# Metaformer block with a routed expert layer: pack 1's row taps in turned partitions, and another order of the second half's work

**Profile.** One profiled execution on the slowest core, in us unless ns is written; L12 is line 12 of the kernel. 1 busy time (PEld: TensorE's weight loads), 2 busy tenths in 40 slices (PEclk: granted clock), 3 DMA queues, 4 the chain that ended last, 5 costly groups with the idle time before them and its releaser, 6 DMA issues.

```text
span 49.7 us, 1751 instructions
## 1 busy us (share of the span) xinstructions
PE 42.2 (85%) x690; PEld 33.2 (67%) x690; DVE 34.0 (68%) x118; ACT 17.1 (34%) x48; POOL 20.4 (41%) x47
## 2 busy tenths in 40 slices
PE   0799999997699999999995999999999099799600
PEld 0787479895467995849854867876875087599400
DVE  0203878979488999931469999879999901998500
ACT  4601655085230040315528043781992600200000
POOL 3790000000699970000000002887499998990000
PEclk9999999999999999999999999999999999999999
DMA  0585312223000000000000000000000000006051
GB/s 0 125 266 93 50 25 85 35 79 79 0 0 13 0 0 13 0 0 0 0 0 0 13 7 0 0 0 0 0 13 0 0 7 0 0 0 205 19 161 37
DMA packets 3541, 1.65 MB, mean 33 GB/s; under 512 B 2158, under 2 KB 3534, under 8 KB 3534
## 3 DMA queue, kind: packets, MB, share of 16 engines
q1 hardware_dynamic: 3486, 1.51, 11.7%
q10 hardware_dynamic: 48, 0.03, 0.2%
HBM read 1.02 MB, written 0.52 MB: 31 GB/s over the span
## 4 chain that ended last, share of the span: by engine, by line
PE 68%; DVE 15%; ACT 4%; issue 3%; POOL 3%; POOLq 0%; DVEq 0%
PE bank L897 12%; PE bank L847 11%; PE bank L999 9%; PE bank L1007 8%; PE bank L830 7%; PE bank L922 5%; PE bank L980 4%; PE bank L877 3%; PE bank L908 3%; PE bank L863 2%; PE bank L958 2%; POOL gated L373 2%; DVE gated L743 1%; DVE m_t L564 1%; ACT g_sb L436 1%
## 5 line engine op out<-in xcount | busy, mean ns | idle before, releaser
L373 POOL TENSOR_TENSOR gated<-p_copy,gater 128x512 f32<-128x512 f32 x9 | 9.2, 1047 | 1.3 <-ACT p_copy L477 1.1
L999 PE MATMUL bank<-ident,gated 128*128 128x128 f32 x52 | 6.4, 275 | 1.3 <-POOL gated L373 1.2
L999 PEld LDWEIGHTS bank<-ident,gated 128*128 128x128 f32 x52 | 5.7, 141 | 2.4 <-POOL gated L373 2.1
L346 POOL TENSOR_TENSOR q_sb<-xn,p_sb 128x240 f32<-128x240 f32 x4 | 2.8, 701 | 9.3 <-DVE z_tok L594 9.2
L897 PE MATMUL bank<-xn,m_t 32*32 32x240 f32 (+3 forms) x224 | 6.1, 353 | 0.5 <-DVE m_t L564 0.5
L980 PE MATMUL bank<-we,t 32*128 32x256 f32 x64 | 6.4, 404 | 0.0
L743 DVE TENSOR_TENSOR gated<-bank,gater 128x512 f32<-128x512 f32 x7 | 4.5, 684 | 2.6 <-PE bank L980 2.6
L379 POOL TENSOR_TENSOR gate<-mix,w1st 128x128 f32<-128x128 f32 x2 | 0.8, 412 | 12.5 <-DVE mix L731 12.5
L477 ACT ACTIVATE p_copy<-bank 128x512 f32<-128x512 f32 x9 | 4.9, 594 | 2.9 <-PE bank L980 2.9
L1007 PEld LDWEIGHTS bank<-ident 128*128 128x128 f32 x24 | 4.1, 246 | 2.6 <-POOL ident L324 1.5
L847 PE MATMUL bank<-z_tok,xn_tok 32*32 32x224 f32 (+3 forms) x256 | 5.6, 310 | 0.0
(11 more groups left out here) (106 smaller groups left out, 61.9 us busy)
## 6 DMA issues: line engine op xcount, KB each, us to landing
x_sb<-in_x_dram SPq DMA_DIRECT2D x2, 128.0 KB, 2.1
x_sb<-in_x_dram SPq DMA_DIRECT2D x1, 256.0 KB, 2.7
out_dram<-out_sb SPq DMA_DIRECT2D x2, 128.0 KB, 1.7
out_dram<-out_sb SPq DMA_DIRECT2D x2, 96.0 KB, 1.8
wr_sb<-in_L_ffn_expert_w_dram SPq DMA_DIRECT2D x4, 32.0 KB
p_sb<-in_L_conv_p_dram SPq DMA_DIRECT2D x1, 128.0 KB
w_sb<-in_L_conv_w_dram SPq DMA_DIRECT2D x1, 112.0 KB
w_sb<-in_L_conv_w_dram SPq DMA_DIRECT2D x1, 84.0 KB
```

The lines of the kernel that those rows point to most:

```text
L373: pool.tensor_tensor(unit_slot(unit), p_copy[:, k, :, :, :], unit_gates(unit), ALU.mult).then_inc(s_srp, 1)
L999: ins = pe.matmul(ps_y[g][:, col:col + TOK], part.rearrange("p n c -> p (n c)"), ident[:, :], start=first, stop=(tile == last_summed(g) an ...
```

**Old kernel.**

| what | value |
|---|---|
| time, median of 3 runs | 51.57 us (51.54 to 51.85) |
| the profiled execution: its own time, its span | 51.75 us, 49.7 us |
| granted TensorE clock over the span | 1.0 |
| PE, weight loads, DVE, ACT, POOL busy | 85%, 67%, 68%, 34%, 41% |
| chain that ended last: PE, DVE, ACT, issue, POOL | 68%, 15%, 4%, 3%, 3% |
| out store of 96 KB or 32 KB on SyncE's queue, issue to landing | 1.8 us, 1.7 us |
| load of x, 128 KB, issue to landing | 2.1 us |
| load of the experts' bias, 16 KB, issue to landing | 3.0 us |

**Task.**

```python
def conv(x):            # x is the input normalised over its channels
    xp = pad(x, rows by 6)
    t1 = stack([xp[:, :, 2*k:2*k+h, :] for k in range(7)], axis=2)
    t3 = p3 * (p2 * t1)
    t5 = roll(p4 * x, 1, axis=3)
    t6 = depthwise_conv(t5, w6)          # 3 row taps, 3 rows apart
    t7 = conv2d(x, w7)                   # 7 column taps, C -> 7C channels
    t8 = einsum('ncs,nks->nck', x, t3) / sqrt(s)
    t9 = einsum('nck,nks->ncs', t8, t7) / sqrt(7 * C)
    return t9 - t6
def ffn(t):             # t is the tokens, normalised
    probs = softmax(t @ router_w + router_b)
    top_p, top_i = top_k(probs, 2); top_p /= sum(top_p)
    out = einsum('bnd,edc->bnec', t, expert_w) + expert_b
    return weighted sum of the two chosen experts' out
x = x + conv(layernorm_over_channels(x))
t = tokens(x); t = t + ffn(layernorm(t))
```

**Change tried.** For half 0 the row taps of pack 1 are made in turned partitions from the start: x of packs 0 and 1 is loaded a second time into `x_res`, pack 1 turned, and pack 1's normalised `xn` is copied by two transfers into `xn_res`, which `rolled(1)` reads. VectorE then adds pack 1's `xt6` itself (`t_added(1)`); TensorE's turned identity product and ScalarE's copy are gone for pack 1 and stay for pack 3. `mixed_weights(1)` is cut in two, the first part ahead of `small_products(0)`, and VectorE's `m_turned(1)` moves ahead of `deviations2(0)`. On TensorE two images of pack 1's products come before `bias(0)`, all of pack 3's products before `expert_sum(0, 2)`, and `gates_turned(1)` before `expert_sum(0, 3)`. VectorE pairs both tiles of pack 3 instead of one, behind `finish(0)`.

```diff
@@ -39,7 +39,7 @@
     POOL_UNITS = [0, 1, 3, 4, 5, 6, 7, 8, 9]
     VECTOR_UNITS = [v for v in range(N) if v not in POOL_UNITS]
     SUM_ORDER = [0, 1, 2, 3, 4, 5, 6, 7]
-    PAIRED = {2 * SH: "gpsimd", 2 * SH + 1: "gpsimd", PACKS * SH - 1: "vector"}
+    PAIRED = {2 * SH: "gpsimd", 2 * SH + 1: "gpsimd", 3 * SH: "vector", 3 * SH + 1: "vector"}
     Y_ORDER = [0, 1, 2]
     G_SCALE = float(S) ** -0.5 * float(CK) ** -0.5
     EPS_C, EPS_T = 1e-6, 1e-5
@@ -63,6 +63,9 @@
         p2_sb = sb("p2_sb", [128, W])
         p4_sb = sb("p4_sb", [128, H, W])
         w6_sb = sb("w6_sb", [128, COLS6])
+
+        x_res = sb("x_res", [128, PH, S])
+        xn_res = sb("xn_res", [128, H, W])
         w7_sb = sb("w7_sb", [128, 2, C * TAPS])
         p3_sb = sb("p3_sb", [128, 2])
         wr_sb = sb("wr_sb", [128, EC + E])
@@ -178,6 +181,8 @@
         dx = [sem(f"dx{g}") for g in range(3)]
         d_p2, d_p4, d_w6, d_w7, d_p3, d_wr, d_rb, d_eb = (
             sem(n) for n in ("d_p2", "d_p4", "d_w6", "d_w7", "d_p3", "d_wr", "d_rb", "d_eb"))
+        d_res = [sem("d_res0"), sem("d_res1")]
+        d_xn = sem("d_xn")
         d_out = sem("d_out")
         zeroed_wr, zeroed_centre = (sem(n) for n in ("zeroed_wr", "zeroed_centre"))
         s_ident, s_blk, s_centre, s_rev, s_ebbd = (
@@ -189,7 +194,7 @@
         s_g, s_gsb, s_gtp, s_gts, s_q, s_m, s_mt, s_conv = (
             sem(n) for n in ("s_g", "s_gsb", "s_gtp", "s_gts", "s_q", "s_m", "s_mt", "s_conv"))
 
-        s_t1 = [sem("s_t1v"), sem("s_t1a")]
+        s_t1, s_t1a = sem("s_t1"), sem("s_t1a")
         s_gtv, s_zv = (sem(n) for n in ("s_gtv", "s_zv"))
         s_eps, s_w1r, s_srp, s_pcopy = (sem(n) for n in ("s_eps", "s_w1r", "s_srp", "s_pcopy"))
         s_sq2, s_ss2, s_small, s_ln2, s_y2, s_n2, s_e2, s_gate, s_gater, s_gtg, s_gtok = (
@@ -271,7 +276,10 @@
             return gated[:, p * SH:(p + 1) * SH, :, n, :]
 
         def wait_t1(engine, p):
-            engine.wait_ge(s_t1[p % PH], p // PH + 1)
+            if p < PACKS - 1:
+                engine.wait_ge(s_t1, p + 1)
+            else:
+                engine.wait_ge(s_t1a, 1)
 
         def group_of(p):
             return [g for g, (q, n) in enumerate(GROUPS) if q <= p < q + n][0]
@@ -307,6 +315,12 @@
                 sp.dma_start(w7_sb[0:KC[a], a, :], w7_v[ks[0]:ks[-1] + 1]).then_inc(d_w7, 16)
             sp.dma_start(rb_sb[:, :], router_b.partition_broadcast(128)).then_inc(d_rb, 16)
             sp.dma_start(eb_sb[:, :], expert_b.unsqueeze(0).broadcast_to([QUADS * QUADS, E, C])).then_inc(d_eb, 16)
+            sp.dma_start(x_res[:, 0, :], x_v[:, 0, :]).then_inc(d_res[0], 16)
+            sp.dma_start(x_res[C:128, 1, :], x_v[0:128 - C, 1, :]).then_inc(d_res[1], 16)
+            sp.dma_start(x_res[0:C, 1, :], x_v[128 - C:128, 1, :]).then_inc(d_res[1], 16)
+            sp.wait_ge(s_xn, 1)
+            sp.dma_start(xn_res[C:128, :, :], xn[0:128 - C, 1, :, :]).then_inc(d_xn, 16)
+            sp.dma_start(xn_res[0:C, :, :], xn[128 - C:128, 1, :, :]).then_inc(d_xn, 16)
             for k, g in enumerate(Y_ORDER):
                 p0, n = Y_GROUPS[g]
                 sp.wait_ge(s_outv, Y_ORDER.index(g) + 1)
@@ -342,10 +356,13 @@
                 pool.memset(rev[:, :, e:e + 1], float(E - e)).then_inc(s_rev, 1)
 
             def rolled(p):
-
-                pool.tensor_tensor(q_sb[:, p, :, 1:W], xn[:, p, :, 0:W - 1], p4_sb[:, :, 0:W - 1],
+                rows = xn[:, p, :, :]
+                if p == 1:
+                    pool.wait_ge(d_xn, 32)
+                    rows = xn_res[:, :, :]
+                pool.tensor_tensor(q_sb[:, p, :, 1:W], rows[:, :, 0:W - 1], p4_sb[:, :, 0:W - 1],
                                    ALU.mult).then_inc(s_q, 1)
-                pool.tensor_tensor(q_sb[:, p, :, 0:1], xn[:, p, :, W - 1:W], p4_sb[:, :, W - 1:W],
+                pool.tensor_tensor(q_sb[:, p, :, 0:1], rows[:, :, W - 1:W], p4_sb[:, :, W - 1:W],
                                    ALU.mult).then_inc(s_q, 1)
 
             def bias_weights():
@@ -443,10 +460,10 @@
                                ps_gt[1][0:KC[1], 0:PH * 128],
                                ACT.Copy, scale=p3_sb[0:KC[1], 1:2]).then_inc(s_gts, 1)
 
-            def second_pack(h):
-                p = h * PH + 1
+            def last_pack():
+                p = PACKS - 1
                 act.wait_ge(s_conv, p + 1)
-                act.activation(t1[:, p, :], ps_conv[p][:, 0:S], ACT.Copy).then_inc(s_t1[1], 1)
+                act.activation(t1[:, p, :], ps_conv[p][:, 0:S], ACT.Copy).then_inc(s_t1a, 1)
 
             def square2(p):
                 h, b = p // PH, p % PH
@@ -487,14 +504,13 @@
             gt_out(0)
             g_out(1)
             gt_out(1)
-            second_pack(0)
             square2(0)
             square2(1)
             rstd_start2(0)
             for unit in POOL_UNITS[:2]:
                 product_copy(unit)
             second_weight(0)
-            second_pack(1)
+            last_pack()
             square2(2)
             square2(3)
             gates_out(0)
@@ -580,7 +596,7 @@
                 acc = xt6[:, p0:p1, o0 * W:o1 * W]
                 ins = dve.scalar_tensor_tensor(
                     acc, q_sb[:, p0:p1, o0 + off:o1 + off, :].rearrange("p i y w -> p i (y w)"), w6_sb[:, j:j + 1],
-                    x_sb[:, p0:p1, :] if j == 1 else acc, ALU.mult, ALU.add)
+                    acc if j != 1 else x_res[:, :, :] if h == 0 else x_sb[:, p0:p1, :], ALU.mult, ALU.add)
                 ins.then_inc(s_xt6, 1)
 
             def row_step(h, step):
@@ -595,11 +611,10 @@
                                   p2_tok[:, :].rearrange("p (o c) -> p o c", o=1).broadcast_to([128, b1 - b0, C]),
                                   ALU.mult).then_inc(s_zv, 1)
 
-            def first_pack(h):
-                p = h * PH
-                dve.wait_ge(s_xt6, COLS6 * (h + 1))
+            def t_added(p):
+                dve.wait_ge(s_xt6, COLS6 * (p // PH + 1))
                 dve.wait_ge(s_conv, p + 1)
-                dve.tensor_tensor(t1[:, p, :], ps_conv[p][:, 0:S], xt6[:, p, :], ALU.add).then_inc(s_t1[0], 1)
+                dve.tensor_tensor(t1[:, p, :], ps_conv[p][:, 0:S], xt6[:, p, :], ALU.add).then_inc(s_t1, 1)
 
             def wide(ap):
                 return ap.rearrange("p (g o) -> p g o", o=1).broadcast_to([*ap.shape, E])
@@ -775,6 +790,8 @@
             gt_out(0)
             to_channels(1)
             dve.wait_ge(d_w6, 16)
+            dve.wait_ge(d_res[0], 16)
+            dve.wait_ge(d_res[1], 32)
             row_step(0, 0)
             m_turned(0)
             row_step(0, 1)
@@ -787,16 +804,17 @@
                     for f in (2 * h, 2 * h + 1):
                         step(f)
 
-            first_pack(0)
+            t_added(0)
+            t_added(1)
             square_sums2(0)
             square_sums2(1)
+            m_turned(1)
             deviations2(0)
             in_step(0, scaled_logits)
-            m_turned(1)
             in_step(0, logits, largest, below_largest, first_keys, first_key)
             in_step(0, first_choice, without_first, second_largest, second_equals, second_keys, second_key,
                     second_choice)
-            first_pack(1)
+            t_added(2)
             in_step(0, mixed_second)
             first_weights(0)
             in_step(0, mixed)
@@ -813,12 +831,11 @@
             in_step(1, mixed)
             scaled_weights(1)
             in_step(1, scaled_gates)
-            for unit in VECTOR_UNITS[1:-2]:
+            for unit in VECTOR_UNITS[1:]:
                 gate_products(unit)
             finish(0)
-            for unit in VECTOR_UNITS[-2:]:
-                gate_products(unit)
-            paired_sum(dve, "vector", PACKS * SH - 1)
+            paired_sum(dve, "vector", 3 * SH)
+            paired_sum(dve, "vector", 3 * SH + 1)
             finish(1)
             finish(2)
 
@@ -865,20 +882,21 @@
                                            ident2[:, back:back + 128])
                     ins.then_inc(s_gtp, 1)
 
-            def mixed_weights(h):
+            def mixed_weights(h, parts=range(2)):
                 pe.wait_ge(d_w7, 32)
                 if h == 0:
                     pe.wait_ge(s_wrc, QUADS + 1)
                 else:
                     pe.wait_ge(s_mt, h)
-                for a in range(2):
+                for a in parts:
                     pe.wait_ge((s_gtv, s_gts)[a], h + 1)
                     for i in range(PH):
                         ins = pe.matmul(ps_m[:, i * TAPS * C:(i + 1) * TAPS * C],
                                         gt_sb[0:KC[a], h, a, i, :, :].rearrange("m n c -> m (n c)"),
                                         w7_sb[0:KC[a], a, :],
                                         start=(a == 0 and i == 0), stop=(a == 1 and i == PH - 1))
-                ins.then_inc(s_m, 1)
+                if parts[-1] == 1:
+                    ins.then_inc(s_m, 1)
 
             def column_taps(h, steps=range(TAPS)):
 
```

(16 more changed lines are left out.)

**After the run.** The kernel now needs 2.2% more time.

The changed kernel takes 52.82 us (52.41 to 53.09), the kernel before took 51.67 us in the same comparison: a ratio of 1.022, with a 95% interval of 1.015 to 1.029. The change makes the kernel slower by 1.1 us, where a gain of about 1.1 us was forecast. The profiled execution was the fastest of the four, 52.41 us with a span of 50.5 us, and the granted clock stayed at 1.0, the 2.4 GHz level, as before.

The account below looks back on a forecast made before the run. The prediction took the chain over TensorE and VectorE as the bound, so half 1's start and TensorE's last work count. 51.57 us less 1.4 us gained plus 0.3 us lost gave 50.5 us, range 49.8 to 51.5 us.

Parts of the forecast that it names:

- a loss of 0.3 us for the transfers: Pack 1's rolled product and what follows slip some 0.6 us; VectorE's idle time takes up most; 0.3 us counted lost.
- The issues: On SyncE, busy until 10.5 us: three more loads at 0.45 us each and two copies, the last issued near 12.4 us.
- The landing: The last copy of pack 1's normalised input was to land near 14.3 us; its reader had started at 13.68 us.
- The slack: VectorE's 0.40 us of idle time before pack 0's sum was to take up most of the 0.6 us slip.
- the gain of 1.4 us: Both gains together, before the transfers' loss: half 1 starting earlier, about 0.6 us, and a shorter end, 0.8 us.
- The share of the first half of the change: Half 1's column taps start 0.9 us earlier, half 0's routing ends 0.5 us earlier, half 1's routing follows by about 0.6 us.
- The share of the end: At the kernel's end: fewer sums, a partly filled TensorE wait and the gates' turn without a wait, counted as 0.8 us.
- The four products that were dropped: Four fewer sums on TensorE at 0.11 us each take 0.44 us from the last 2.20 us.
- The 1.2 us in which TensorE waited for GpSimd: The 1.21 us wait before tile 2's sums was to be partly filled with pack 3's products.
- The way to a slower kernel: Copies queued behind 256 KB of loads land at 16.5 us, both halves slip nearly 2 us: 52.2 us; slower by over 1%: 0.11.

**Why the prediction was wrong.**

**The main cause.** The change sends pack 1's normalised input through a copy from SBUF to SBUF, and what reads that copy stood 2.0 us earlier in the kernel before. GpSimd idled 1.97 us for it; VectorE's row taps, the sums of packs 0 and 1 and everything of half 1 slipped behind it. With the same transfers issued but not waited for (pack 1's row taps then come from the wrong images), the kernel took 50.91 us instead of 52.82 us, so this wait costs 1.9 us; with no new transfers at all it took 50.58 us. The kernel before took 51.67, 51.69 and 51.87 us beside these three, so the differences are good to some 0.2 us.

**The step that failed: a loss of 0.3 us for the transfers.** The prediction had the copy issued near 12.4 us, landed near 14.3 us, its reader 0.6 us late, and half of that delay swallowed by 0.40 us in which VectorE idled ahead of pack 0's sum. The term measured 2.2 us (52.82 - 50.58). Between the profiled executions, 52.41 and 50.58 us, it is 1.8 us: the reader was 2.0 us late instead of 0.6 us, which is 1.4 us of the miss, and 0.2 us was absorbed instead of 0.3 us. The other 0.4 us is that the profiled execution of the changed kernel was the fastest of four (52.41 to 53.09 us); no trace shows the slower ones.

- The issues. SyncE needed 0.59 us each for the first of the second loads and the first copy, where 0.45 us was counted, so that the last copy was issued at 12.78 us.
- The landing. I took 1.8 us, the duration of the output's stores from SBUF. The copies, from SBUF to SBUF, took 2.9 and 2.8 us: issued right behind 256 KB of loads, in a stretch from 10 to 13 us whose DMA share was 0.49 (0.23 in the kernel before). The experts' bias load ahead of them went from 3.0 to 4.0 us as well. That the loads ahead are what slows the copies is not shown: no run issues the copies without them, and a busy stretch alone doesn't do it, since three of the stores ran together at a DMA share of 0.73 and took 1.7 to 1.8 us, while the last copy landed at 15.6 us in a stretch in which the DMA share had fallen to 0.00. So why the copies took about 1 us longer than the stores stays open. Part of the time lies in the issue itself: the last copy's took 1.17 us, and in the profiled execution of the kernel with pack 1's products in one piece, where the first copy's issue was the long one and the last copy's took 0.60 us from 13.90 us on, the last copy landed 1.9 us after its start, at 15.8 us. The Trainium skill, "DMA: Bandwidth & Descriptors", section "Anatomy of one DMA — SWDGE (gpsimd) path", fits a transfer as a fixed 2.0 us, mostly completion, plus bytes over 436 GB/s; by that page 96 KB is estimated at 2.2 us. It describes transfers issued by GpSimd, these are SyncE's, and the trace's 2.9 us decides here.
- The slack. 0.40 us before pack 0's sum isn't the slack of the path, because the change itself put another reader ahead of it: TensorE now makes the first part of half 1's mixing before pack 0's small products, and that part needs a VectorE result (`gt_sb`) which comes in program order behind the late row taps. In the changed kernel TensorE idled 1.04 us for it. Without transfers that part started at 21.36 us, right behind the column taps; with them at 23.14 us, 1.8 us later, so of a 2.0 us delay only 0.2 us was absorbed. Pack 0's sum itself slipped by less, from 21.55 to 22.91 us. That moving this part back would restore some slack is read from the trace; it wasn't tried, and it could restore only a part, as the sum's own slip is still 1.4 us.

**The place in the queue.** With the bias loads moved behind the copies, nothing left out, the copy landed 1.0 us earlier and the kernel took 51.43 us, 0.6% below the 51.69 us of the kernel before beside it. So the loss is one of when the copy is issued and how long it takes, not of the work that the change puts on the engines.

**What nearly held: the gain of 1.4 us.** Without transfers the change is worth 1.2 us (a ratio of 0.977 to the 51.87 us of the kernel before beside it; interval 1.0 to 1.5 us). The share of the first half of the change, the earlier start of half 1, was right in size: pack 2's small products start at 29.59 us instead of 30.16 us, 0.57 us earlier, where 0.6 us was forecast. One step on the way to it was not: half 1's column taps were forecast 0.9 us earlier and start 1.35 us earlier (25.23 instead of 26.58 us), and 0.80 us of that is lost again. TensorE then idles until VectorE has made the sum of pack 2, which stands in its program behind half 0's routing and ran at 29.08 us instead of 29.63 us; in the kernel before TensorE didn't idle there. So VectorE's routing now sets when half 1 goes on. Whether this sum placed earlier in VectorE's program would give some of the 0.80 us wasn't tried.

The share of the end was too high: 0.8 us forecast, 0.42 us in the traces, and 0.6 us of time (interval 0.4 to 0.8 us) for a kernel that has the reordered end alone. The four products that were dropped made the last stretch 1.76 us instead of 2.20 us, as forecast. The 1.2 us in which TensorE waited for GpSimd became a wait of 0.76 us for a copy by ScalarE, because pack 3's products need a bank of PSUM that holds pack 2's.

**A rival that fell.** Pack 1's products, cut in two pieces, take TensorE 1.1 us more than in one. With them in one piece the kernel took 52.76 us with the copy's wait and 50.99 us without, against 52.82 and 50.91 us: nothing comes back. In the trace GpSimd then waited 0.72 us for its copies, and TensorE 0.39 us for GpSimd's pair sums near the end, so GpSimd's weighting and pairing bound that stretch as closely as TensorE does.

**The way to a slower kernel** was named in the prediction, a late copy, but at 16.5 us for 52.2 us. It landed at 15.6 us, less late, and already cost more. The landing, 1.3 us later than assumed, is the largest part of what turned a forecast gain of 1.1 us into a loss of 1.1 us; the smaller gain at the end is another. The landing time came from other transfers, at another place in the queue, so that path should have had far more than a chance of 0.11.

**What to carry to other kernels.**

Work moved from an engine into a transfer is paid for at the reader: take the landing time from transfers in the same stretch of the trace, not from stores at its end. Here the two bias loads issued just ahead of the new transfers took 3.3 and 3.0 us in the kernel before, and would have given a better number than the stores' 1.8 us. Before counting an idle gap as slack, check that the same change hasn't put another reader of the late engine ahead of the gap. If a copy must be on the path, issue it ahead of the loads that are needed later; here, moving two small bias loads behind it was worth 1.4 us (1.0 us between the profiled executions).

**What the runs showed of the hardware.**

- Most issues on SyncE's queue took 0.42 to 0.76 us, but in each of the five kernels that issue the two copies, one of the two took longer: 1.07 to 1.21 us in three, 1.59 and 1.72 us in the others. It was the second copy in four of them and the first in one. What it waited for stays open.
- Of the second loads of x, the one of 128 KB was issued at 10.56 us and took 4.3 us, and the one of 96 KB, issued at 11.19 us, took 2.5 us: the later one landed about 1.2 us earlier. The Trainium skill, "DMA: Bandwidth & Descriptors", section "Queues, rings and completion order", says that completion isn't first in, first out per issuing engine; the trace agrees.
- In the chain of the changed kernel eight instructions of 32x256 on two images took TensorE 1.06 us (1.22 us for one such piece), and 16 of them on four images 1.11 us: half the work in the same time. Pack 1's products, cut in two pieces, took 2.28 us; in one piece they took 1.17 us.
